# 32-head attention: rotated pairs on the same partitions of two column blocks, no product with swapped weights, sums in four parts

## The edit

The 256 features are laid out so that the first members of all rotated pairs lie on the 128 partitions of one column block and the second members on the same partitions of the next. The weights are reordered once on ScalarE for this, in the buffers that held the swapped weights; the query weights' part is now one copy and the key weights' part one, where there were two of each. One product per part is left: queries use bank `TP` and keys bank `Y[0]`, and the keys' product no longer waits for the rotated queries. VectorE multiplies the one bank by cosine and by sine, and then writes the difference and the sum to the halves of the partitions that the heads are on, in four instructions of 64 partitions by 256 columns in place of one of 128 by 512. The angle frequencies and the mask of heads are built for the new order at the start of the kernel.

```diff
@@ -1095,17 +1095,14 @@
                 done(pe, ang_ready, s, 1)
             else:
                 done(pe, rope_ready, s, 2 * j - 1)
-        else:
-            done(pe, rope_ready, s, 2 * j)
         cols = bass.ds(s * W + j * CW, CW)
-        for bank, wq, wk in ((TP, l1_wq, l1_wkv), (Y[0], l1_wqs, l1_wks)):
-            for hf in range(KD):
-                out_cols = bank[:, hf * CW:(hf + 1) * CW]
-                if i == 0:
-                    for k in range(KD):
-                        last = mm(out_cols, wq[:, k, hf * P:(hf + 1) * P], XNT[:, k, cols], k == 0, k == KD - 1)
-                else:
-                    last = mm(out_cols, wk[:, hf * P:(hf + 1) * P], CTXT[:, cols])
+        for x in range(2):
+            out_cols = (TP, Y[0])[i][:, x * CW:(x + 1) * CW]
+            if i == 0:
+                for k in range(KD):
+                    last = mm(out_cols, l1_wqs[:, k, x * P:(x + 1) * P], XNT[:, k, cols], k == 0, k == KD - 1)
+            else:
+                last = mm(out_cols, l1_wks[:, x * P:(x + 1) * P], CTXT[:, cols])
         last.then_inc(rope_mm.sem, 1)
 
     def rope_v_pe(pe, s, j):
@@ -1161,9 +1158,14 @@
         def halves(x):
             return x.rearrange("p (k c) -> p k c", k=KD)
 
-        nc.vector.tensor_tensor(halves(r_a), halves(TP), both(r_cos), ALU.mult)
-        link(nc.vector.tensor_tensor(halves(r_b), halves(Y[0]), both(r_sin), ALU.mult))
-        nc.vector.tensor_tensor((l1_q, l1_k)[i][:, :, cols], halves(r_a), halves(r_b), ALU.add).then_inc(rope_ready.sem, 1)
+        bank, dst = (TP, Y[0])[i], (l1_q, l1_k)[i]
+        nc.vector.tensor_tensor(halves(r_a), halves(bank), both(r_cos), ALU.mult)
+        link(nc.vector.tensor_tensor(halves(r_b), halves(bank), both(r_sin), ALU.mult))
+        for x, op in enumerate((ALU.subtract, ALU.add)):
+            for hf in range(KD):
+                rows, to = slice(hf * 64, (hf + 1) * 64), slice(x * 64, (x + 1) * 64)
+                ins = nc.vector.tensor_tensor(dst[to, hf, cols], halves(r_a)[rows, x, :], halves(r_b)[rows, 1 - x, :], op)
+        ins.then_inc(rope_ready.sem, 1)
         done(dve, rope_ready, s, 2 * j + i)
 
     def rope_context(dve, s):
@@ -3086,18 +3088,21 @@
             pool.wait_ge(ident_made, made)
 
 
-        fv = freq[:].rearrange("c (h p x t) -> c h p x t", h=L1H // KD, p=2, x=2)
+        fv = freq[:].rearrange("c (h p x) -> c h p x", h=L1H, p=2)
         ordered(nc.gpsimd.memset(freq[:], 0.0))
         for x, f in enumerate((1.0, 10000.0 ** -0.5)):
-            ordered(nc.gpsimd.affine_select(out=fv[:, :, :, x, :], in_=fv[:, :, :, x, :], compare_op=ALU.not_equal, fill=f, base=0,
-                                            pattern=[[0, L1H // KD], [-1, 2], [0, 2]], channel_multiplier=1))
-
-        sel, hd = head_sel8, L1HD
-        groups = P // (NB * hd)
-        ordered(nc.gpsimd.memset(sel[:], 1.0))
-        for sign, base in ((1, 0), (-1, hd - 1)):
-            ordered(nc.gpsimd.affine_select(out=sel[:], in_=sel[:], compare_op=ALU.is_ge, fill=0.0, base=base,
-                                            pattern=[[-sign * NB * hd, groups], [-sign * hd, NB]], channel_multiplier=sign))
+            ordered(nc.gpsimd.affine_select(out=fv[:, :, :, x], in_=fv[:, :, :, x], compare_op=ALU.not_equal, fill=f, base=0,
+                                            pattern=[[0, L1H], [-1, 2]], channel_multiplier=1))
+
+        hd = L1HD // 2
+        groups = P // (NB * L1HD)
+        parts = (head_sel8[:], iota[:, 0:groups * NB].rearrange("p (r j) -> p r j", r=groups))
+        for x, sel in enumerate(parts):
+            ordered(nc.gpsimd.memset(sel, 1.0))
+            for sign, base in ((1, 0), (-1, hd - 1)):
+                ordered(nc.gpsimd.affine_select(out=sel, in_=sel, compare_op=ALU.is_ge, fill=0.0, base=base - sign * x * P // 2,
+                                                pattern=[[-sign * NB * hd, groups], [-sign * hd, NB]], channel_multiplier=sign))
+        ordered(nc.gpsimd.tensor_tensor(out=parts[0], in0=parts[0], in1=parts[1], op=ALU.add))
         ordered(nc.gpsimd.memset(row_mask[:], 1.0))
         for x, (sign, base) in enumerate(((-1, MAIN - 1), (1, -MAIN))):
             ordered(nc.gpsimd.affine_select(out=row_mask[:, x:x + 1], in_=row_mask[:, x:x + 1], compare_op=ALU.is_ge, fill=0.0, base=base,
@@ -3202,10 +3207,8 @@
         for s in range(0, NS):
             ffn0_act(act, 1, s)
         act.wait_ge(in_l1x, 16 * 5)
-        for w, ws in ((l1_wq.rearrange("p k (n t) -> p (k n) t", t=2), l1_wqs.rearrange("p k (n t) -> p (k n) t", t=2)),
-                      (l1_wkv[:, 0:D].rearrange("p (n t) -> p n t", t=2), l1_wks.rearrange("p (n t) -> p n t", t=2))):
-            nc.scalar.activation(ws[:, :, 0], w[:, :, 1], ACT.Copy, scale=-1.0)
-            ins = nc.scalar.activation(ws[:, :, 1], w[:, :, 0], ACT.Copy)
+        nc.scalar.activation(l1_wqs.rearrange("p k (t n) -> p k t n", t=2), l1_wq.rearrange("p k (n t) -> p k t n", t=2), ACT.Copy)
+        nc.scalar.activation(l1_wks.rearrange("p (t n) -> p t n", t=2), l1_wkv[:, 0:D].rearrange("p (n t) -> p t n", t=2), ACT.Copy)
 
         nc.scalar.activation(l1_bias[:], l1_bias[:], ACT.Copy, scale=gates[:, 1:2]).then_inc(l1w_ready, 1)
         act.wait_ge(l1w_ready, 1)
```

## What the kernel has to compute

```python
x = x + jnp.tanh(g_xattn[1]) * _L1_xattn_ref(_layernorm(x), ctx_1024, pos, pos, Wq, Wkv, Wout, bout)

def apply_axial_rope(x, pos):            # x: b, n, 32 heads, 8
    freqs = 10000.0 ** (-jnp.arange(2) / 2)
    ang = pos[..., :, None] * freqs
    cos, sin = jnp.cos(ang)[:, :, None], jnp.sin(ang)[:, :, None]
    xr = x.reshape(b, n, h, 2, 2, 2)     # position, frequency, pair
    x1, x2 = xr[..., 0], xr[..., 1]
    return jnp.stack([x1 * cos - x2 * sin, x1 * sin + x2 * cos], axis=-1).reshape(b, n, h, d)

q = apply_axial_rope((x @ Wq).reshape(b, n, 32, 8), pos_map)
k, v = jnp.split(ctx @ Wkv, 2, axis=-1)
k = apply_axial_rope(k.reshape(b, ctx_n, 32, 8), ctx_pos_map)
w = jax.nn.softmax(jnp.einsum('bqhd,bkhd->bhqk', q, k) / np.sqrt(8), axis=-1)
return jnp.einsum('bhqk,bkhd->bqhd', w, v.reshape(b, ctx_n, 32, 8)).reshape(b, n, 256) @ Wout + bout
```

## Baseline

| | |
|---|---|
| median of 3 runs | 2554.75 us (2550.02 to 2561.36) |
| profiled execution | 2563.32 us, span 2561.6 us |
| TensorE, products busy | 2172.5 us, 85% of the span |
| VectorE busy | 1291.3 us, 50% |
| ScalarE busy | 1187.9 us, 46% |
| GpSimd busy | 966.3 us, 38% |
| granted TensorE clock, mean | 0.936 of full speed |

### Its profile

How to read it: one execution, slowest core, us unless ns; L and a number is a source line. 1 busy time by engine, 2 the same in 40 slices (tenths; PEclk the granted TensorE clock), 3 DMA queues, 4 the chain that set the end, 5 groups by cost and what they waited for, 6 DMA issues and landing times.

```text
span 2561.6 us, 37762 instructions
## 1 busy us (share of the span) xinstructions
PE 2172.5 (85%) x11449; PEld 1511.0 (59%) x11449; DVE 1291.3 (50%) x3522; ACT 1187.9 (46%) x3572; POOL 966.3 (38%) x883
## 2 busy tenths in 40 slices
PE   5999999779999987958999999888999588881773
PEld 4566666757676654635666666545666366661762
DVE  2445544466667564326655655343334557771223
ACT  3444444335555444325665555432333478870221
POOL 1111211033343443534444545412556202457563
PEclk8999999989999998979999999899999699995896
DMA  9999300200000031650000000233666231210898
GB/s 348 358 350 341 100 1 1 67 1 1 1 18 3 16 86 44 103 140 1 1 1 1 29 8 36 74 111 98 103 103 96 75 83 42 87 57 5 212 242 198
DMA packets 218720, 233.18 MB, mean 91 GB/s; under 512 B 31451, under 2 KB 210419, under 8 KB 217756
## 3 DMA queue, kind: packets, MB, share of 16 engines
q1 hardware_dynamic: 181276, 182.62, 23.6%
q0 software_dynamic: 37248, 48.14, 10.4%
HBM read 95.36 MB, written 143.85 MB: 93 GB/s over the span
## 4 chain that ended last, share of the span: by engine, by line
PE 30%; DVE 6%; issue 6%; DMA 5%; POOL 4%; ACT 4%; SPq 1%; POOLq 0%; DVEq 0%; ACTq 0%
PE ps L129 24%; DMA moe_sum<-work 4%; POOL f_rows L2839 2%; ACT work L2532 1%; PE ps L552 1%; PE ps L578 1%; PE ps L1870 1%; PE ps L1885 1%; POOL rk L437 1%; ACT work L635 1%; PE ps L406 1%; POOL moe_sum L2947 0%; PE ps L1635 0%; DVE mx L687 0%; SPq L2809 0%
## 5 line engine op out<-in xcount | busy, mean ns | idle before, releaser
L129 PE MATMUL ps<-weights,work 128*128 128x126 f32 (+7 forms) x3328 | 698.7, 343 | 65.2 <-DVE work L3001 33.5
L129 PEld LDWEIGHTS ps<-weights,work 128*128 128x128 f32 (+2 forms) x3328 | 469.7, 194 | 126.2 <-issue 73.7
L129 PE MATMUL ps<-work,weights 128*128 128x512 f32 (+3 forms) x1456 | 493.9, 465 | 3.2 <-ACT work L644 3.2
L129 PE MATMUL ps<-xn_T,weights 128*128 128x512 f32 (+5 forms) x1056 | 385.0, 500 | 14.5 <-DVE weights L1146 6.7
L129 PEld LDWEIGHTS ps<-work,weights 128*128 128x128 f32 (+2 forms) x1456 | 224.0, 188 | 88.2 <-issue 75.3
L1948 POOL DMA_INDIRECT f_sum<-work x120 | 185.3, 1544 | 192.3 <-ACT work L1909 147.2
L722 POOL TENSOR_TENSOR work<-work,rinv 128x512 f32<-128x512 f32 x128 | 133.3, 1042 | 298.5 <-DVE rinv L670 275.5
L129 PEld LDWEIGHTS ps<-xn_T,weights 128*128 128x128 f32 (+3 forms) x1056 | 168.2, 191 | 116.7 <-issue 96.8
L1018 POOL TENSOR_TENSOR work<-weights,head_sel 128x512 f32<-128x512 f32 x128 | 134.2, 1052 | 230.1 <-PE ps L129 200.1
L968 ACT ACTIVATE work<-ps,n_negm 128x128 f32<-128x128 f32 x512 | 145.6, 371 | 134.0 <-DVE n_negm L995 130.5
L635 ACT ACTIVATE work<-ps,negm,rq 128x128 f32<-128x128 f32 x256 | 113.8, 454 | 148.5 <-DVE negm L690 148.5
(11 more groups left out here) (321 smaller groups left out, 3484.9 us busy)
## 6 DMA issues: line engine op xcount, KB each, us to landing
f_rows<-weights SPq DMA_DIRECT2D x25, 2176.0 KB, 19.5
work<-f_rows SPq DMA_DIRECT2D x120, 136.0 KB, 2.5
weights<-in_L_ffn_gate_up_proj SPq DMA_DIRECT2D x32, 384.0 KB, 4.8
f_rows<-weights SPq DMA_DIRECT2D x4, 2592.0 KB, 24.8
work<-f_rows SPq DMA_DIRECT2D x64, 162.0 KB, 4.4
f_sum<-weights SPq DMA_DIRECT2D x4, 2176.0 KB, 15.9
weights<-in_L_ffn_W SPq DMA_DIRECT2D x96, 88.0 KB
moe_sum<-weights SPq DMA_DIRECT2D x3, 2176.0 KB, 18.0
```

Of the source, the lines that this page charges most:

```text
L129: return nc.tensor.matmul(out, lhsT, rhs, start=start, stop=stop, skip_group_check=True)
```

## A guess before measuring

TensorE was taken to bound the attention's steady part. Products 19.5 plus start 5.4 less 5.5 for VectorE's sums gave 19.4 us saved, so 2535.5 us, between 2524 and 2547.

## Timing with the edit

New time over old: 0.9973, so close to no change.

| kernel | median, us | runs | ratio to before (95%) |
|---|---|---|---|
| before | 2560.4 (2549.65 to 2600.58) | 20 | |
| after | 2553.14 (2544.19 to 2564.24) | 20 | 0.9973 (0.9961 to 0.9985) |

The change is worth 6.9 us (0.0027), where 19.4 were forecast. One of the 20 executions before, the one of 2600.58 us, counts as slow and is left out of the ratio; without it the median is 2560.08 us. So what the change does is to be read in between: 431.5 us before, 429.4 in the profiled execution after, 424.1 in a second one.

The account below looks back on a forecast made before the run.

Parts of the forecast that it names:

- Products: TensorE in the attention's steady part: halving the rotated queries' and keys' products (25.3 and 13.7 us) removes 19.5 us.
- The start of the stage: Start of the attention, first product to first value product: 14.3 us becomes 8.9, so 5.4 us saved.
- The freed wait of the keys' products: Keys' products stop waiting for the queries' rotation; some waits become waits for the copy, so nothing was counted.
- The length of four sums: VectorE, steady attention: four sums take 1.8 us against 1.07 for one, some 11 us more for 15 blocks.
- The share that shows: Steady attention: of VectorE's some 11 us added, half, 5 to 6 us, shows by holding TensorE up.

## Review

### Why the prediction of 19.4 us less was wrong

The main cause: the sums written in four parts cost 26 to 28 us, about four fifths of what the rest of the change saves, where 5.5 were forecast. With one sum in place of four, and all else as in the kernel after, the kernel took 2527.1 us, 0.9865 of before. (That kernel leaves out the subtraction and the gathering of a head's features, so it is right in time alone.) With four sums it takes 0.9973 of before.

Point by point:

- **Products.** The forecast took 19.5 us of TensorE's products out of the steady part and moved the end with them: this nearly held. With the products halved, one sum and the keys' products still waiting for the rotated queries, the steady part fell from 407.8 to 390.4 us and the time to 0.9928 of before, 18 us less; the stages behind started earlier by that.
- **The start of the stage.** 5.4 us were forecast to the values' product; it was 4.4 (14.3 to 9.9). VectorE takes 3.1 us for each of the two blocks, not the 2.8 that were put. The values' product that follows and the first product for scores take 2.07 and 1.91 us instead of 1.13 and 1.12, at half the clock, so 3.6 us are left at the first product for scores (15.4 to 11.8).
- **The freed wait of the keys' products.** It was counted as nothing. It gives 10 us with one sum (2537.5 to 2527.1 us, 7.4 of them in the steady part) and 8 with four (2561.1 to 2553.3). This error was to the good side.
- **The length of four sums.** They were taken as 1.8 us a block against 1.07 for the old sum, 11 us more for 15 blocks (14 lie in the steady part). Undisturbed they take 1.72 us, so this side of the comparison was right. But the 1.07 was a mean with waits for GpSimd in it; undisturbed the old sum takes 0.69. And four sums of two SBUF operands wait for GpSimd too: in the steady part they take 33.8 us for 14 blocks, 2.4 each, 18.5 us more than the old sums took in 14 blocks before and 21 more than in the kernel with one sum. With the sine product written back to PSUM, so that each sum reads one operand there, the same 56 sums took 23.5 us and the time fell to 0.9927 of before.
- **The share that shows.** This is the step that failed most: half of the sums' added time, "5 to 6 us", was to show. Against the kernel with one sum the four sums add 20 to 21 us to VectorE's steady part, and 13 to 17 us of it show as idle time of TensorE alone. VectorE was read as having time to spare, 19 us busy of 30. But the rotations stand in groups: two in steps 1 and 3, two in steps 21 and 24. There VectorE is busy without a gap (629.95 to 635.88 us in the trace), and TensorE stops at VectorE's copy of the transposed probabilities, which stands behind the group: its wait for this copy is 22.5 to 25.6 us with four sums and 11.4 with one. The same idle time shows with all the products in place (13.8 us in the kernel before with four sums on their own partitions).
- **The clock.** It was not in the forecast. In the profile of the kernel after, seven of the eight falls of the granted clock to 1.2 GHz, half, within the steady part come 0.3 to 1.2 us behind a wait of TensorE of 1.9 to 3.2 us, and the eighth inside one of 4.6 us; the products in such a stretch take about twice as long (2.07 us for 1.13 at the start of the stage). In the steady part that is 36.0 and 31.5 us of half clock in two executions of the kernel after, 17.0 us with one sum. For the same matmul records TensorE is busy 363.8 and 362.0 us against 354.4. So 8 to 9 us of the loss are waits paid a second time. In the kernel before four sums cost 10.8 us and not 26, and this is most of the difference: there the busy time did not grow.

From the kernel with one sum to the kernel after the steady part grows by 20.9 or 26.0 us (383.0 to 403.9 or 409.0), of which 13.3 or 16.6 are idle time and 7.6 or 9.4 longer busy time, and the start of the stage by 2.7 (9.1 to 11.8 from the first product to the first for scores). How the idle time divides between longer sums and their place ahead of the copy isn't settled further, and why the clock falls for longer only where the products are halved stays open.

GpSimd's hold agrees with the Trainium skill, "SBUF — State Buffer", "Who interferes with whom": a VectorE instruction with two SBUF inputs contends with a GpSimd instruction that reads SBUF, and the one that came second is blocked. By that rule, as an estimate, a sum of 418 ns that comes just behind the start of a mask of 1.04 us takes at most 1.46; the longest is 1.36, and none with a PSUM operand is above 0.43.

### What to carry to other kernels

A busy share of 63% doesn't say that an engine has time where the change puts work: look at the stretch between the waits that other engines have on it, and price added instructions there as shown nearly in full (here 13 to 17 of 20 to 21 us as idle time, and 8 to 9 more as slower products). Split an instruction by partitions and each part takes as long as one over all of them; a part with two SBUF operands can also be held up by GpSimd, so leave one operand in PSUM where it comes from. When you price an instruction against an old one, compare undisturbed with undisturbed, or mean with mean. Put added work behind what the engine that sets the pace waits for: with the sums a step later and the sine product in PSUM, the same change gave 0.989 to 0.991.

### What the runs showed of the hardware

- A VectorE sum of 64x256 has a median of 421 ns, one of 128x256 425, one of 128x512 693: half the partitions save 4 ns, half the columns 268.
- Four sums that cross from one half of the partitions to the other take 1.72 us undisturbed; four that stay on their partitions take 1.53. The Trainium skill, "VectorE: DVE Perf Modes", "Two Vector instructions with no wait between them", has an instruction wait for all earlier ones when the start quadrant of its input or its output differs from that of the last; in the crossing order the second, third and fourth sum have such a change, in the other order only the third. The trace agrees: a sum with the change starts 423 to 433 ns behind the one in front, a sum without it 343, so about 0.09 us for each.
- At the start of the stage the values' product takes 2.07 us behind a wait of 5.42 us for VectorE (the kernel after) and 1.13 behind one of 2.52 (one sum), but also 2.07 behind one of 2.21 (one sum, keys' wait kept): the length of the last wait alone doesn't tell at which clock a product runs.
